# Pool adds up the two feature chunks of a norm, in a six-stage transformer kernel on one core

## The diff under test

Pool adds the two chunks of the squares (`summed`), and for a layernorm those of `x` (`summed_x`), into the first half of `norm.sq` (which is `norm_xn` in the MLP); a mean is then one product. In self and cross attention the mean, the root, the scaling and the masking stand one quad later, in media attention the steps are spread anew and six instead of eight projection jobs stand ahead of the output product. In the feed-forward the next group's `root` moves from tile 1 to tile 3, and Pool's additions stand behind its work on the weights. In the fusion the addition of turn u stands ahead of `x_low(u + 2)`.

```diff
         def mean(self, eng, g):
-            for c in range(FC):
-                mm = eng.matmul(self.mean_bank, mean_w[:], x_t[:, c, bass.ds(g * GT, GT)], start=c == 0, stop=c == FC - 1)
-            mm.then_inc(self.mean_ready.sem, 1)
+            eng.wait_ge(self.sum_ready.sem, self.sum_ready.upto(g, 1))
+            eng.matmul(self.mean_bank, mean_w[:], self.sq[:, 0, :], start=True, stop=True).then_inc(self.mean_ready.sem, 1)

         def tensor(self, eng, g):
+            eng.wait_ge(self.sum_ready.sem, self.sum_ready.upto(g, self.sum_ready.per_group))
+            eng.matmul(self.square_bank, mean_w[:], self.sq[:, 0, :], start=True, stop=True).then_inc(self.mean_ready.sem, 1)
+
+        def summed_x(self, eng, g):
+            eng.wait_ge(self.mean_ready.sem, self.mean_ready.upto(g, 0))
+            eng.tensor_tensor(self.sq[:, 0, :], x_t[:, 0, bass.ds(g * GT, GT)], x_t[:, 1, bass.ds(g * GT, GT)], ALU.add)\
+               .then_inc(self.sum_ready.sem, 1)
+
+        def summed(self, eng, g):
             eng.wait_ge(self.sq_ready.sem, self.sq_ready.upto(g, 1))
-            for c in range(FC):
-                mm = eng.matmul(self.square_bank, mean_w[:], self.sq[:, c, :], start=c == 0, stop=c == FC - 1)
-            mm.then_inc(self.mean_ready.sem, 1)
+            eng.tensor_tensor(self.sq[:, 0, :], self.sq[:, 0, :], self.sq[:, 1, :], ALU.add).then_inc(self.sum_ready.sem, 1)
...
@@ self attention (cross attention alike, with its scaling at (3, 0))
             def pe_front(eng, g, at, slot):
                 if slot == 0:
-                    if at == 1:
+                    if at == 2:
                         mean(eng, g)
...
             def dve_front(eng, g, at, slot):
-                if (at, slot) == (2, 2):
+                if (at, slot) == (3, 1):
...
-                    elif at == 1:
+                    elif at == 2:
                         norm.inverse_root(eng, g)
...
             def pool_front(eng, g, at, slot):
-                if at in (3, 4) and slot == 0 and g:
+                if (at, slot) == (1, 0):
+                    norm.summed(eng, g)
+                elif at in (4, 5) and slot == 0 and g:
                     norm.there(eng, g)
                     eng.wait_ge(s["v_ready"].sem, s["v_ready"].upto(g - 1, GROUP))
-                    masked(eng, g, at - 3)
+                    masked(eng, g, at - 4)
...
@@ expert MLP, Pool, behind weights_low(0..3) and masked(0, 1)
                     def body(g, more):
                         if more:
+                            norm.summed(eng, g + 1)
                             eng.wait_ge(s["xnl_ready"].sem, s["xnl_ready"].upto(g + 1, 1))
...
@@ media attention
-            AFTER_OUTPUT = 8
-            slots = [(n, c) for n in range(3, 6) for c in range(3)][1:] + \
+            AFTER_OUTPUT = 6
+            slots = [(3, 1), (4, 1), (4, 2), (5, 0), (5, 1), (5, 2)] + \
                     [(n, c) for n in range(9, 16) for c in range(3)][1:][:len(jobs) - AFTER_OUTPUT]
             def pe_front(eng, g, at, slot):
-                if (at, slot) == (0, 0):
+                if (at, slot) == (0, 2):
                     mean(eng, g)
-                elif (at, slot) == (2, 0):
+                elif (at, slot) == (3, 0):
                     norm.tensor(eng, g)
...
-                if (at, slot) == (0, 2):
+                if (at, slot) == (1, 1):
                     centre(eng, g)
...
+                    norm.summed_x(eng, g)
+                elif (at, slot) == (2, 0):
+                    norm.summed(eng, g)
...
@@ feed-forward, Pool, behind its four pieces of weights
+                    def body(g, more):
+                        if more:
+                            norm.summed_x(eng, g + 1)
+                            norm.summed(eng, g + 1)
+                    ahead_over_groups(eng, lambda: None, body)
@@ feed-forward, ACT
                             if t == 1 and more:
                                 norm.square(eng, g + 1)
+                            if t == 3 and more:
                                 norm.root(eng, g + 1)
...
@@ memory fusion, Pool
-                    for u in range(1, TURNS):
-                        x_low(u)
+                    x_low(1)
+                    for u in range(TURNS):
+                        norm.summed(eng, u)
+                        if u + 2 < TURNS:
+                            x_low(u + 2)
```

More of the change, by code:

```diff
@@ L241, in __init__ @@
             self.sq_ready = own_signal("sq_ready", 1)
+            self.sum_ready = own_signal("sum_ready", 1 if bias is None else 2)
             self.mean_ready = own_signal("mean_ready", 1 if bias is None else 2)
@@ L527, in group_start @@
             eng.wait_ge(s["x_done"].sem, s["x_done"].upto(g, 0))
-    AFTER_NORM = 4
+    AFTER_NORM = 6
     def around(front, back, beyond, own=None):
@@ L616, in _ @@
                     step(eng.memset(eps_cols[:, 1:2], EPS_LN))
+                    norm.summed(eng, 0)
                     eng.wait_ge(s["loaded"].sem, s["loaded"].total)
@@ L882, in pe_beyond @@
             def pe_beyond(eng, at, slot):
-                if (at, slot) == (1, 0):
+                if (at, slot) == (2, 0):
                     mean(eng, GROUPS, next_norm, 0)
@@ L892, in act_beyond @@
                     next_norm.square(eng, 0)
-                elif (at, slot) == (1, 0):
+                elif (at, slot) == (2, 0):
                     next_norm.inverse_root(eng, 0)
             def dve_beyond(eng, at, slot):
-                if (at, slot) == (2, 2):
+                if (at, slot) == (3, 1):
                     for ready in (s["xv_ready"], s["xl_ready"]):
@@ L900, in dve_beyond, with pool_beyond @@
                     next_norm.scaled(eng, 0)
+            def pool_beyond(eng, at, slot):
+                if (at, slot) == (1, 0):
+                    next_norm.summed(eng, 0)
             split.src_there = lambda eng, g, i: eng.wait_ge(s["rot_ready"].sem, s["rot_ready"].upto(g, 2 * i + 2))
@@ L920, in _ @@
                     eng.memset(val[:], 0.0).then_inc(s["setup_p"].sem, 1)
-                    att.pool(eng, around(pool_front, None, lambda *step: None))
+                    att.pool(eng, around(pool_front, None, pool_beyond))
                 @block.scalar
@@ L1045, in dve_front @@
             def dve_front(eng, g, at, slot):
-                if (at, slot) == (2, 1):
+                if (at, slot) == (3, 0):
                     if g:
@@ L1094, in act_beyond, with pool_front, pool_beyond @@
                     next_norm.square(eng, 0)
-                elif (at, slot) == (1, 0):
+                elif (at, slot) == (2, 0):
                     next_norm.inverse_root(eng, 0)
             def dve_beyond(eng, at, slot):
-                if (at, slot) == (2, 1):
+                if (at, slot) == (3, 0):
                     eng.wait_ge(s["proj_ready"].sem, s["proj_ready"].upto(GROUPS - 1, 1))
                     next_norm.scaled(eng, 0)
+            def pool_front(eng, g, at, slot):
+                if (at, slot) == (1, 0):
+                    norm.summed(eng, g)
+            def pool_beyond(eng, at, slot):
+                if (at, slot) == (1, 0):
+                    next_norm.summed(eng, 0)
             with nc.Block() as block:
@@ L1127, in _ @@
                     eng.wait_ge(s["setup_p"].sem, s["setup_p"].upto(0, 3))
-                    att.pool(eng, lambda *step: None)
+                    att.pool(eng, around(pool_front, None, pool_beyond))
                 @block.scalar
@@ L1132, in _ @@
                     eng.wait_ge(s["setup_p"].sem, s["setup_p"].upto(0, 1))
-                    first_front(eng, act_front, start=AFTER_NORM)
+                    first_front(eng, act_front, start=4)
                     att.scalar(eng, around(act_front, None, act_beyond))
@@ L1138, in _ @@
                     eng.wait_ge(s["setup_p"].sem, s["setup_p"].upto(0, 1))
-                    first_front(eng, dve_front, start=AFTER_NORM)
+                    first_front(eng, dve_front, start=4)
                     att.vector(eng, around(dve_front, dve_back, dve_beyond))
@@ L1146, in _ @@
                     weights_there(eng, 1)
-                    first_front(eng, pe_front, start=AFTER_NORM)
+                    first_front(eng, pe_front, start=4)
                     att.tensor(eng, around(pe_front, pe_back, pe_beyond))
@@ L1565, in pe_beyond @@
             def pe_beyond(eng, at, slot):
-                if (at, slot) == (0, 0):
-                    eng.wait_ge(s["x_done"].sem, s["x_done"].upto(0, FC))
+                if (at, slot) == (0, 2):
                     mean(eng, GROUPS, next_norm, 0)
-                elif (at, slot) == (2, 0):
+                elif (at, slot) == (3, 0):
                     next_norm.tensor(eng, 0)
@@ L1595, in pool_beyond @@
             def pool_beyond(eng, at, slot):
-                if (at, slot) == (4, 0):
+                if (at, slot) == (0, 0):
+                    eng.wait_ge(s["x_done"].sem, s["x_done"].upto(0, FC))
```

(5 more changed lines are left out.)

## What the kernel has to compute

```python
def rms_norm(x, w):                       # layer 0: three times; layers 2 and 3: of the fused value
    var = jnp.mean(x * x, axis=-1, keepdims=True)
    return w * (x * jax.lax.rsqrt(var + EPS))
def layernorm(x, g, b):                   # layer 1: twice
    mu = jnp.mean(x, axis=-1, keepdims=True)
    var = jnp.var(x, axis=-1, keepdims=True)
    return (x - mu) * jax.lax.rsqrt(var + EPS) * g + b
# layer 0
x = x + where(vm, attn(rms_norm(x)) @ v_dense, attn(rms_norm(x)) @ l_dense)
x = x + cross_attn(rms_norm(x), encoder) @ cdense
mi = rms_norm(x)
x = x + where(vm, silu(mi@v_gate)*(mi@v_up)@v_down, silu(mi@l_gate)*(mi@l_up)@l_down)
# layer 1
x = x + tanh(attn_gate) * media_attn(layernorm(x), media) @ Wo
x = x + tanh(ff_gate) * gelu(layernorm(x) @ W1) @ W2
# layers 2 and 3
ctx = softmax(x @ mem.T / sqrt(D)) @ mem
x = rms_norm(x + sigmoid([x, ctx] @ W_gate.T + b) * ctx)
```

## Where the time went without the edit

| stretch, us | what runs | PE | DVE | ACT | POOL | PE clock |
|---|---|---|---|---|---|---|
| 130 to 240 | self attention | 93.52 | 61.45 | 53.40 | 36.22 | 0.94 |
| 240 to 480 | mostly cross attention | 172.22 | 138.68 | 144.57 | 83.14 | 0.84 |
| 530 to 742 | expert MLP | 192.73 | 95.61 | 70.33 | 35.28 | 0.96 |
| 770 to 1130 | media attention, start of the feed-forward | 340.53 | 151.42 | 148.15 | 94.00 | 0.98 |
| 1150 to 1260 | feed-forward | 94.02 | 43.74 | 51.93 | 8.84 | 0.91 |
| 1275 to 1366 | memory fusion | 73.83 | 45.14 | 62.21 | 11.77 | 0.96 |

### One profiled run, no edit

The page is one execution under the profiler, slowest core; times in us unless marked ns, Lnnn a source line. Parts: engine busy times, 40 slices in busy tenths (PEclk is TensorE's granted clock), DMA queues, the critical chain, the costliest instruction groups (busy, mean ns, idle before and its releaser), DMA issues. The chain is left out here.

```text
span 1366.4 us, 18003 instructions
## 1 busy us (share of the span) xinstructions
PE 1142.8 (84%) x5968; PEld 719.1 (53%) x5968; DVE 658.7 (48%) x1152; ACT 635.3 (46%) x2069; POOL 335.6 (25%) x281
## 2 busy tenths in 40 slices
PE   2687979783588787989898999999999979896996
PEld 0344444541344444768685455545546646675663
DVE  5446555672466764544533344435435424442553
ACT  1146363660677764332333353524335325543775
POOL 4033323242243437101011031312213230002210
PEclk9989989998678968999999999999999999998998
DMA  5202020205112102000002000000000000001001
GB/s 174 92 1 93 1 93 1 93 1 175 29 40 55 47 1 93 1 0 0 0 0 70 8 1 9 0 1 9 1 1 1 1 19 1 0 0 50 1 16 47
DMA packets 32453, 41.98 MB, mean 31 GB/s; under 512 B 2546, under 2 KB 27762, under 8 KB 32115
## 3 DMA queue, kind: packets, MB, share of 16 engines
q1 hardware_dynamic: 31664, 40.38, 9.2%
q10 hardware_dynamic: 706, 0.57, 0.2%
HBM read 19.97 MB, written 2.10 MB: 16 GB/s over the span
## 5 line engine op out<-in xcount | busy, mean ns | idle before, releaser
L429 ACT ACTIVATE p<-pair,nmax 128x128 f32<-128x128 f32 x768 | 272.1, 370 | 324.2 <-DVE nmax L450 323.8
L439 POOL TENSOR_TENSOR p<-p,recip 128x512 f32<-128x512 f32 x192 | 202.5, 1055 | 574.2 <-DVE recip L457 574.2
L469 DVE COPY pt<-pair 128x512 f32<-128x512 f32 x192 | 131.6, 685 | 178.2 <-PE pair L418 178.0
L450 DVE TENSOR_REDUCE nmax<-pair 128x4 f32<-128x512 f32 x192 | 131.4, 685 | 110.5 <-PE pair L393 109.9
L418 PE MATMUL pair<-ident,p 128*128 128x128 f32 x768 | 134.1, 301 | 40.0 <-POOL p L439 39.6
L429 ACT ACTIVATION_READ_ACCUMULATOR p<-pair,nmax 128x1 f32 x768 | 159.7, 208 | 0.0
L418 PEld LDWEIGHTS pair<-ident,p 128*128 128x128 f32 x768 | 90.7, 150 | 99.0 <-POOL p L439 60.0
L346 PE MATMUL pair<-xe,w_part 128*128 128x512 f32 x480 | 121.6, 406 | 15.2 <-DVE hid L1234 14.6
L346 PE MATMUL pair<-hid_part,w_part 128*128 128x512 f32 x456 | 116.9, 397 | 9.3 <-DVE hid_part L1732 8.3
L346 PEld LDWEIGHTS pair<-xe,w_part 128*128 128x128 f32 x480 | 94.2, 197 | 38.2 <-DVE hid L1234 17.1
L346 PEld LDWEIGHTS pair<-hid_part,w_part 128*128 128x128 f32 x456 | 86.7, 191 | 30.4 <-ACT hid_part L1703 9.5
(11 more groups left out here) (199 smaller groups left out, 1686.8 us busy)
## 6 DMA issues: line engine op xcount, KB each, us to landing
weights_b<-parts SPq DMA_DIRECT2D x36, 128.0 KB
stack<-parts SPq DMA_DIRECT2D x36, 128.0 KB
q_stack<-parts SPq DMA_DIRECT2D x24, 128.0 KB
k_stack<-parts SPq DMA_DIRECT2D x24, 128.0 KB
weights_a<-parts SPq DMA_DIRECT2D x24, 128.0 KB
context<-in_ctx SPq DMA_DIRECT2D x8, 256.0 KB, 3.5
weights_a<-in_w SPq DMA_DIRECT2D x2, 1024.0 KB, 7.0
out_x<-x_t SPq DMA_DIRECT2D x4, 512.0 KB, 3.1
```

The lines of the kernel that those rows point to most:

```text
L429: e = eng.activation(self.p[:, n % 3, h, :], s_pair[:, n % 2, h * SEQ:(h + 1) * SEQ], ACT.Exp, bias=self.nmax[:, n % 2, h:h + 1], accum_ou ...
L439: eng.tensor_tensor(self.p[:, m % 3], self.p[:, m % 3], self.recip[:, m % 3].unsqueeze(2).to_broadcast([P, QUAD, SEQ]), ALU.mult)\
L450: eng.tensor_reduce(self.nmax[:, n % 2, :], s_pair[:, n % 2, :].rearrange("p (h k) -> p h k", h=QUAD), AX_X, ALU.max, negate=True).then_in ...
L469: eng.tensor_copy(self.pt[:, m % self.depth].rearrange("p h k -> p (h k)"), t_pair[:, m % 2, :]).then_inc(s["pt_ready"].sem, 1)
```

## Forecast, written ahead of the run

PE was taken to set the pace in media attention, MLP and feed-forward, with norms elsewhere as hand-overs between engines; -5 - 4 - 9 - 4 - 1 + 6 + 8 + 2 + 1 = -6 us gave 1364 us, range 1347 to 1382.

## Measured

New time over old: 1.0241, so slower.

The changed kernel takes 1403.52 us, the median of five runs (1401.27 to 1409.73), against 1371.91 us for the kernel before (five runs, 1363.31 to 1377.94). The ratio is 1.0241 with a 95% interval of 1.0207 to 1.0274: 2.4% slower, and outside the forecast range of 1347 to 1382 us.

The account below looks back on a forecast made before the run.

Parts of the forecast that it names:

- come straight off the time: about -5 us: Media attention: eight halved means, each taking about 0.66 us off PE, shorten the time directly, about -5 us.
- may also drop its clock: +2: PE, idle while it waits for Pool, may run at a lower clock: +2 us.
- The stalls behind Pool's weights, +8 and +6 us: First groups of MLP (+8) and feed-forward (+6): PE stands until Pool finishes its weights and then adds.
- The next group's root later in ACT's program in the feed-forward, -9 us: Feed-forward: root at tile 3 mostly removes PE's 2.77 us wait and the slower products behind it in three groups: -9.
- further -4 us for the single products in the feed-forward: Feed-forward: six halved means take -4 us off the time, counted beside the -9 of the root's move.
- about -4 net: Self and cross attention: squares wait becomes a Pool wait, product halves, masking comes closer to its projection: about -4 us net.
- Half of a mean's two products saves 0.66 us: Every mean: both chunks hold PE for 1.31 us, so one product instead of two takes off about 0.66 us.
- The fusion -1: Memory fusion: Pool's addition, about a microsecond, replaces one product and a start that came late anyway: -1 us.
- the first media norm +1: The first norm of media attention is serial, so the change costs +1 us there.
- strongest way to the slower side: Stalls stand in full, root's wait shifts to DVE's reciprocal, additions delay probabilities: about 1379 us; slower by over 1%: 0.22.

## Looking back

### Why the prediction was wrong

It forecast 1364 us, a gain of 6, and the kernel took 1403.52 us, against 1371.91 us before. The main cause of the loss is that TensorE's program, which runs in order, now stands before a sum that Pool has not made yet, and that its clock then falls to the lower level for longer than the wait. In media attention's second group PE stood for 3.53 us before the mean of x and the next 20 us ran at a granted clock of 0.50, with eight score products at 2.07 us instead of 1.16. With the means of x by two products again, and Pool's addition of x left out, the kernel took 1378.09 us, 25.4 us less. By single executions some 18 us of these lie in media attention and 7 in the feed-forward, where the wait had been forecast. With only the wait for Pool's sum of x added in media attention to the kernel before, its two products kept, it took 1393.30 us, 21.2 us more.

Step by step:

- **Eight of the halved means, in media attention, "come straight off the time: about -5 us": this is the step that failed.** Media attention took 23.5 us more. The term priced what PE no longer does and left out when Pool can deliver. Pool's addition there stands behind the scaling of the last quad's probabilities and behind the mask row; the scaling needs DVE's reciprocal, and that stands behind the maximum of the very scores that PE has just made. So PE always comes early, however much idle time Pool has on average (it was busy for 25% of the span). With the mean of x taken behind the next quad's scores and contexts, and Pool's additions and the single products kept, the wait fell to 1.11 us and the kernel to 1385.40 us, 18.1 us less. The rival, that the steps' later places or the six projection jobs cost the time, can hold at most the 5 us that media attention still took more than before in the kernel with two products for x.
- **The idle PE "may also drop its clock: +2": far too small.** By the mean granted clock, 205 us of the span before and 341 us after ran at the lower level. In media attention a wait of about 4 us, added alone, cost 7.7 and 10.9 us in the two groups that had it, so the slower products behind the wait cost about as much as the wait itself in one group, and well over it in the other.
- **The stalls behind Pool's weights, +8 and +6 us: right in place and size.** PE waited 8.40 us in the MLP's first group and 6.02 us in the feed-forward's. With Pool's addition moved in front of its last piece of weights in the MLP, the kernel took 1393.42 us, 10.1 us less.
- **The next group's root later in ACT's program in the feed-forward, -9 us: right, a little small.** On the kernel before, that move alone gave 1359.92 us, 12.4 us less. It is much the largest gain in the change, and it does not use the additions. The forecast's further -4 us for the single products in the feed-forward were too much: four kernels with them took 64.9 to 65.0 us from the second group on, and the one with the moved root alone 66.6.
- **Self and cross attention, "about -4 net": wrong in sign.** Cross attention took about 7 us more (164.5 against 157.6 us, means of four executions each) at a granted clock of 0.67 to 0.73 instead of 0.75 to 0.82; self attention did not change. With both stages as before, the changed kernel took 4.1 us less, a difference not clear of noise. The wait before the mean hardly changed (1.25 us for the squares before, 1.19 us for the sum after); new is a wait for the scaling that moved nearer to its reader, 1.09 us instead of 0.23. That this wait brings the clock down was not shown.
- **Half of a mean's two products saves 0.66 us: too low.** At full clock the next product starts 0.45 us after one product's start, where it started 1.31 us after that of two: a saving of 0.86. In media attention it did not show, as single products with a wait of 1.11 us and two products for the mean of x without that wait took nearly the same, 349.0 and 349.9 us. It showed in the MLP, which the forecast left out of this sum: from tile 8 on it took 158.7 to 159.3 us in the five kernels with single products there, against 161.2 to 161.5 us in the three with two.
- **The fusion -1, the first media norm +1: they became +2.6 and +3.6.** Ahead of media attention PE waited 3.75 and 3.80 us for the two sums, where it had stood for 1.65 and 2.46 us. In the fusion it waited 0.79 us for the sum in each of seven turns and 5.25 us in the last one, where only the last had a wait over 0.3 us, of 3.92 us. Pool's addition takes 1.26 us, not a microsecond, and DVE takes 0.69 us for one of the same size. That Pool needs about twice DVE's time for an addition of two tensors is also in the Trainium skill ("GPSIMD Engine Reference", section "3.1 Elementwise — side-by-side cycle accounting"); here the ratio is 1.83.

The forecast named as its strongest way to the slower side that both stalls stand in full, that the root's move only shifts a wait, and that the additions delay the probabilities, and priced it at 1379 us. The stalls did stand, but the root's move gained, and the larger part of the loss came from PE's own waits in media attention, which it did not name.

Added up from the changed kernel, the three measured repairs (25.4, 10.1 and 4.1 us) would leave about 1364 us, an estimate, since they were not run together. That is no less than the 1359.92 us of the moved root alone: the 2.5 us in the MLP and 1.6 us in the feed-forward that the halved products gave were, by this estimate, taken up by the other stages. What stays open is the remaining 5 us in media attention and what brings cross attention's clock down.

### What to carry to other kernels

When work is moved from the busiest engine to an idle one, the price is not the idle engine's busy time but when its answer is there: follow that engine's program backwards from the new operation, and if anything ahead of it depends on what the waiting engine has only just done, the wait is certain. Ask for the result several steps later, or put the producer earlier in its program; here asking for it behind one more quad's scores and contexts took the wait from 3.53 to 1.11 us. Price a wait of TensorE with the slower matmuls behind it: a wait of 4 us cost 8 to 11 us here, against the 0.86 us that the saved product was worth.

### What the hardware showed beyond that

How long the clock stays down behind a wait did not follow the length of the wait. In media attention of the changed kernel a wait of 3.53 us was followed by some 19 us at the lower level (0.50 from 877 to 897 us, the wait ended at 878.13). In the same execution a wait of 6.02 us in the feed-forward, which ended at 1174.84 us, was followed by less than 6 us (0.50 up to 1180.4, 1.00 from 1181), and in the MLP's second group a wait of 4.86 us by about 6:

```profile
624.71 5.49 PE L354 MATMUL pair<-xe,w_part 128*128 128x512 f32 x12 [4.86 <-DVE hid L1257]
```

```profile
624.00:631.00 7.00, 6.29 (x15) 4.94 (x16) 5.35 (x5) 2.34 (x4) 0.00 (x0) 0.51 0.00 0
631.00:638.00 7.00, 7.00 (x33) 5.76 (x32) 4.37 (x7) 2.70 (x4) 0.00 (x0) 1.00 0.00 0
```

What runs behind the wait differs: in the MLP and the feed-forward streams of 512-column products, in media attention small products of 128 columns that hand over to other engines at every quad. Whether that is a reason was not tested, and it cannot be the only one. With the wait alone added to the kernel before, the same wait of 4.03 us stood at the same place in two groups, and the lower level lasted to about 874 us in one, 9 us behind the wait's end at 864.27, and to about 980 us in the other, 16 us behind its end at 963.28.
